# Masking the wrong side of the diagonal on TensorE in the outer key tiles of a decayed attention

**Trace summary.** How to read it: one execution, slowest core, us unless ns; L and a number is a source line. 1 busy time by engine, 2 the same in 40 slices (tenths; PEclk the granted TensorE clock), 3 DMA queues, 4 the chain that set the end, 5 groups by cost and what they waited for, 6 DMA issues and landing times.

```text
span 670.0 us, 11614 instructions
## 1 busy us (share of the span) xinstructions
PE 553.7 (83%) x4048; PEld 223.2 (33%) x4048; DVE 528.5 (79%) x1791; ACT 356.6 (53%) x444; POOL 268.8 (40%) x284
## 2 busy tenths in 40 slices
PE   3357988789998998898989999899888888888835
PEld 1211323243333433433344334333343334322322
DVE  3669769988888988888898978898879888875334
ACT  2430456556654665566555665466556655547611
POOL 4000136016744476247813773449422322224131
PEclk9975679988997999899997999799989999889958
DMA  3474833553153232634074406333443400100000
GB/s 93 135 163 114 227 84 80 178 112 74 25 187 82 66 95 94 170 73 96 2 233 100 86 14 197 87 79 69 144 110 65 95 2 2 33 2 18 1 16 16
DMA packets 54266, 58.94 MB, mean 88 GB/s; under 512 B 6592, under 2 KB 41472, under 8 KB 54208
## 3 DMA queue, kind: packets, MB, share of 16 engines
q1 hardware_dynamic: 53648, 56.36, 32.5%
q0 software_dynamic: 560, 1.84, 0.9%
HBM read 30.26 MB, written 27.26 MB: 86 GB/s over the span
## 4 chain that ended last, share of the span: by engine, by line
PE 56%; DVE 30%; SPq 4%; DMA 3%; issue 3%; ACT 3%; POOL 1%; DVEq 0%; POOLq 0%
PE o_acc L465 17%; DVE max_junk L707 16%; PE rowscore L454 10%; PE work L517 7%; PE work L480 5%; PE work L521 4%; PE score L420 3%; PE score L440 2%; DVE score L696 2%; SPq L307 2%; PE score L425 2%; DVE stats L667 2%; PE work L496 2%; PE work L511 2%; DVE hid L751 1%
## 5 line engine op out<-in xcount | busy, mean ns | idle before, releaser
L707 DVE CUSTOM_DVE_ANT_0 max_junk<-rowscore,fix_row 128x512 bf16<-128x512 f32 x512 | 335.4, 683 | 46.5 <-PE rowscore L454 44.0
L585 ACT ACTIVATE probs<-score 128x1024 f32<-128x1024 f32 x256 | 262.0, 1024 | 185.0 <-PE score L440 181.9
L454 PE MATMUL rowscore<-k_op,q_op 48*128 48x512 bf16 x512 | 171.9, 417 | 53.0 <-DVE row_max L707 45.6
L833 POOL TENSOR_TENSOR rstd<-rstd,minus_half 128x4 f32<-128x4 f32 x32 | 32.6, 1019 | 315.8 <-DVE rstd L689 315.8
L465 PE MATMUL o_acc<-probs,v_op 128*32 128x512 f32 x1024 | 147.2, 649 | 1.1 <-ACT probs L585 1.1
L696 DVE TENSOR_TENSOR score<-score,fix_key 128x256 f32<-128x256 f32 x256 | 108.8, 425 | 10.1 <-PE score L429 10.0
L454 PEld LDWEIGHTS rowscore<-k_op,q_op 48*128 48x128 bf16 x512 | 40.7, 94 | 226.9 <-DVE row_max L707 171.7
L440 PE MATMUL score<-q_op,shift_rows 50*128 50x128 bf16 x512 | 76.8, 229 | 4.6 <-DVE score L696 4.6
L429 PE MATMUL score<-q_op,k_op 48*128 48x128 bf16 x512 | 75.9, 226 | 0.0
L420 PE MATMUL score<-q_op,k_op 50*128 50x256 bf16 (+2 forms) x384 | 70.7, 286 | 1.6 <-DMA q_op<-neg_max 1.4
L425 PE MATMUL score<-q_op,k_op 50*128 50x256 bf16 (+2 forms) x384 | 66.1, 280 | 0.0
(11 more groups left out here) (116 smaller groups left out, 613.8 us busy)
## 6 DMA issues: line engine op xcount, KB each, us to landing
qk_rows<-parts SPq DMA_DIRECT2D x32, 384.0 KB, 3.3
q_op<-qk_rows SPq DMA_DIRECT2D x64, 192.0 KB, 3.9
k_op<-qk_rows SPq DMA_DIRECT2D x64, 192.0 KB, 4.7
qk_rows<-parts SPq DMA_DIRECT2D x32, 256.0 KB, 3.4
qk_rows<-parts SPq DMA_DIRECT2D x32, 128.0 KB, 3.2
x_in<-L_attn_x SPq DMA_DIRECT2D x8, 256.0 KB, 2.8
q_op<-neg_max SPq DMA_DIRECT2D x128, 4.0 KB
x_res<-L_attn_x SPq DMA_DIRECT2D x8, 256.0 KB, 4.7
```

Of the source, the lines that this page charges most:

```text
L454: pe.matmul(rowscore[:, e, :], q_op[batch][rows, FORM_A, h, P * qt:P * qt + P], k_op[batch][rows, KEY_A, h, :], start=True, stop=True).the ...
L585: nc.scalar.activation(probs[:, n % 4], score[:, n % 2], ACT.Exp, scale=SCORE_SCALE).then_inc(exp_done, 1)
L707: nc.vector.tensor_tensor_reduce(out=max_junk[:, e, :], in0=rowscore[:, e, :], in1=fix_row[:, first:first + S], scale=1.0, scalar=-3.0e38, ...
L833: nc.gpsimd.tensor_tensor(rstd[which][:], rstd[which][:], minus_half[:], ALU.pow).then_inc(root_ready[which], 1)
```

**Starting point.**

| | us |
|---|---|
| median of 3 runs (lowest to highest) | 672.83 (670.4 to 674.73) |
| the profiled execution | 671.91 |
| its span in the profile | 670.0 |
| PE busy (matmuls) | 553.7 (83%) |
| DVE busy | 528.5 (79%) |
| ACT busy | 356.6 (53%) |
| POOL busy | 268.8 (40%) |
| mean granted TensorE clock | 0.908 of full speed |

**Task.**

```python
x = layernorm(x)                                  # (8, 512, 128), 16 heads of 8 channels
q, k, v = x @ W_q, x @ W_k, x @ W_v
latent = (k + v) @ W_down_kv
k_rec, v_rec = heads(latent @ W_up_k), heads(latent @ W_up_v)
scores = einsum('bhqd,bhkd->bhqk', heads(q), k_rec) / sqrt(128)
scores = scores * exp(-0.01 * abs(t[:, None] - t[None, :]))
attn = softmax(scores, axis=-1)
out = einsum('bhqk,bhkd->bhqd', attn, v_rec) @ W_o
# then x + layernorm(out), a SiLU-gated feed-forward of 384 channels, and again x + layernorm
```

**Patch.** For the first and the last tile of keys the correction on VectorE is left out. There the form-A product with the row maximum covers the diagonal block too, and a product of a unit matrix with a constant triangle of -1e30 is added, so that the wrong side becomes zero after the exponential. The form-B products of these diagonal blocks are gathered in a ninth step of each head group: four blocks of 128 queries for both halves of the heads, each with its own triangle, one more exponential of 128x1024, and one more addition to `o_acc`, in blocks of 128 queries. The two inner tiles of keys keep `fix` and `shift`. A phase has 36 steps; row maxima run 17 steps ahead, two or one in a step, and all jobs have new places.

```diff
 J = HID // P
 HG = 4
 NG = H // HG
-SLOTS = 2 * T * NG
-GS = SLOTS // NG
+MASKED = (0, 3)
+GS = 2 * T + 1
+SLOTS = GS * NG
+SUMS = T + 1
+FIXES = 2 * (T - len(MASKED))
+TILES = (2, 2, 1, 2, 2, 1, 2, 2, 2)
...
+EXCLUDED = -1e30
...
-PRE = ((7.5, "xT", 0), (9, "q", 0), (12.5, "k", 0))
-NEXT = ((6.5, "v", 0), (25, "maxT", 4))
-ATT = ((2, "maxT", 1), (10, "maxT", 2), (13.5, "oT", 0), (18.5, "oT", 1), (19.5, "maxT", 3), (30.5, "oT", 2))
-POST = ((0.5, "oT", 3), (1.5, "aT", 0), (5, "y", 0), (14, "x1T", 0), (16, "gate", 0), (17, "gate", 1), (20, "up", 0),
-        (21, "gate", 2), (22, "up", 1), (23.5, "up", 2),
-        (24.5, "down", 0), (27.5, "down", 1), (29, "down", 2), (29.5, "down", 3))
-
-READ = {"oT": 1.25, "gate": 1.25, "up": 1, "maxT": 1, "down": 2}
-X_SUMS, X_MOMENTS, X_APPLY = 1, 2.25, 2
-Y_SUMS, Y_MOMENTS, Y_APPLY, RESIDUAL = 6.5, 7, 8, 8
-X1_SUMS, X1_MOMENTS, X1_APPLY = 12, 13, 13
-F_MOMENTS, F_APPLY, FINAL = 31.5, 31, 31
-PARTS = ((9, "form", 0), (11, "first", 0), (14, "rest", 0), (15, "form", 1), (16, "first", 1), (18, "rest", 1),
-         (19, "second", 0), (23, "second", 1), (24, "third", 0), (27, "third", 1))
-LEAD = 14
-MAX_TILES = 2
+PRE = ((6.5, 'xT', 0), (7.0, 'q', 0), (10.0, 'k', 0))
+NEXT = ((28.5, 'maxT', 4), (35.5, 'v', 0))
+ATT = ((4.0, 'maxT', 1), (12.5, 'maxT', 2), (16.5, 'oT', 0), (20.5, 'oT', 1), (21.5, 'maxT', 3), (34.5, 'oT', 2))
+POST = ((0.5, 'oT', 3), (1.5, 'aT', 0), (3.5, 'y', 0), (17.0, 'x1T', 0), (18, 'gate', 0), (19, 'gate', 1), (22, 'up', 0), (23, 'gate', 2), (24.0, 'up', 1), (25.0, 'up', 2), (28.0, 'down', 0), (30.0, 'down', 1), (32.0, 'down', 2), (33.5, 'down', 3))
+
+READ = {'oT': 1.25, 'gate': 0.25, 'up': 1, 'maxT': 1.25, 'down': 2}
+X_SUMS, X_MOMENTS, X_APPLY = 0, 0, 3
+Y_SUMS, Y_MOMENTS, Y_APPLY, RESIDUAL = 7.0, 8.0, 14, 15
+X1_SUMS, X1_MOMENTS, X1_APPLY = 15.0, 15.25, 16
+F_MOMENTS, F_APPLY, FINAL = 35.5, 35, 35
+PARTS = ((11, 'form', 0), (13, 'first', 0), (15, 'form', 1), (16, 'rest', 0), (17, 'first', 1), (20, 'rest', 1), (21, 'second', 0), (25, 'second', 1), (32, 'third', 0), (33, 'third', 1))
+LEAD = 17
...
-    g, first = (n + LEAD) // GS, (n + LEAD) % GS * MAX_TILES
+    g, m = (n + LEAD) // GS, (n + LEAD) % GS
     _, nxt, att, _ = runs(p)
     if not (nxt if g >= NG else att):
         return g, ()
-    return g, range(first, first + MAX_TILES)
+    return g, range(sum(TILES[:m]), sum(TILES[:m + 1]))
+
+
+def block_of(n):
+
+    m = n % GS
+    return (None, None) if m == 2 * T else (m // 2, m % 2)
+
+
+def is_fixed(n):
+
+    kt, _ = block_of(n)
+    return kt is not None and kt not in MASKED
+
+
+def fix_number(p, n):
+
+    return (NG * p + n // GS) * FIXES + len([m for m in range(n % GS + 1) if is_fixed(m)])
+
+
+def sum_number(p, n):
+
+    return (NG * p + n // GS) * SUMS + n % GS // 2 + 1
...
+        unit = sb("unit", [P, P], BF16)
+        other_side = sb("other_side", [P, 2, P], BF16)
...
+            def exclude(n, cols, side_b):
+
+                for e in range(2):
+                    mm = pe.matmul(score[:, n % 2, e, cols], unit[:], other_side[:, side_b, :],
+                                   start=False, stop=True, skip_group_check=True)
+                return mm
+
             def scores(n):
 
-                g, kt, pair = n // GS, n % GS // 2, n % 2
+                g, (kt, pair) = n // GS, block_of(n)
                 if n % GS == 0:
                     pe.wait_ge(max_in, 16 * DMAS_MAX * (p * NG + g + 1))
                 wait(pe, exp_done, SLOTS * p + n - 1)
+                if kt is None:
+                    for i in range(2 * len(MASKED)):
+                        h, t, cols = 2 * g + i // len(MASKED), MASKED[i % len(MASKED)], slice(P * i, P * i + P)
+                        keys = slice(P * t, P * t + P)
+                        for e in range(2):
+                            rows = side(e, ALL_ROWS)
+                            pe.matmul(score[:, n % 2, e, cols], k_op[par][rows, KEY_B, h, keys],
+                                      q_op[par][rows, FORM_B, h, keys], start=True, stop=False, skip_group_check=True)
+                        mm = exclude(n, cols, 1)
+                    mm.then_inc(shifted, 1)
+                    return
                 h = 2 * g + pair
                 keys = slice(P * kt, P * kt + P)
-                after, before = slice(P * kt + P, S), slice(0, P * kt)
-                if kt < T - 1:
-                    for e in range(2):
-                        rows = side(e, ALL_ROWS)
-                        pe.matmul(score[:, n % 2, e, after], k_op[par][rows, KEY_A, h, keys],
-                                  q_op[par][rows, FORM_A, h, after], start=True, stop=True, skip_group_check=True)
+                after, before = slice(P * kt + (P if is_fixed(n) else 0), S), slice(0, P * kt)
                 if kt > 0:
                     for e in range(2):
                         rows = side(e, ALL_ROWS)
                         pe.matmul(score[:, n % 2, e, before], k_op[par][rows, KEY_B, h, keys],
                                   q_op[par][rows, FORM_B, h, before], start=True, stop=True, skip_group_check=True)
+                if after.start < S:
+                    for e in range(2):
+                        rows = side(e, ALL_ROWS)
+                        pe.matmul(score[:, n % 2, e, after], k_op[par][rows, KEY_A, h, keys],
+                                  q_op[par][rows, FORM_A, h, after], start=True, stop=is_fixed(n), skip_group_check=True)
+                if not is_fixed(n):
+                    exclude(n, keys, 0).then_inc(shifted, 1)
+                    return
                 for e in range(2):
                     rows = side(e, ROWS)
                     mm = pe.matmul(score[:, n % 2, e, keys], k_op[par][rows, KEY_A, h, keys],
 
             def shift(n):
 
-                g, kt, pair = n // GS, n % GS // 2, n % 2
-                pe.wait_ge(fixed, SLOTS * p + n + 1)
+                g, (kt, pair) = n // GS, block_of(n)
+                pe.wait_ge(fixed, fix_number(p, n))
...
             def weighted(n):
 
                 v = v_op[par] if n >= 0 else v_op[nxt]
-                g, kt = n % SLOTS // GS, n % GS // 2
-                pe.wait_ge(exp_done, SLOTS * p + n + 2)
+                g, (kt, _) = n % SLOTS // GS, block_of(n)
+                pe.wait_ge(exp_done, SLOTS * p + n + (1 if kt is None else 2))
                 if kt == 0:
                     wait(pe, o_copied, NG * p + g)
-                for i in range(HG):
-                    mm = pe.matmul(o_acc[32 * i:32 * i + 32, :], v[:, kt, g * HG + i, :],
-                                   probs[:, (n + i // 2) % 4, i % 2, :], start=kt == 0, stop=kt == T - 1)
+                if kt is None:
+                    for j, t in enumerate(MASKED):
+                        queries = slice(P * t, P * t + P)
+                        for i in range(HG):
+                            first = P * (len(MASKED) * (i // 2) + j)
+                            mm = pe.matmul(o_acc[32 * i:32 * i + 32, queries], v[:, t, g * HG + i, :],
+                                           probs[:, n % 4, i % 2, first:first + P], start=False, stop=True,
+                                           skip_group_check=True)
+                else:
+                    for i in range(HG):
+                        mm = pe.matmul(o_acc[32 * i:32 * i + 32, :], v[:, kt, g * HG + i, :],
+                                       probs[:, (n + i // 2) % 4, i % 2, :], start=kt == 0, stop=kt == T - 1,
+                                       skip_group_check=True)
                 mm.then_inc(pv_done, 1)
...
                 pe.wait_ge(turned_copied, 3)
+                pe.wait_ge(masks_ready, 3)
             if att:
                 scores(0)
             row_scores(0, 0)
             for n in range(SLOTS):
 
                 row_scores(n, 1)
-                if att:
+                if att and is_fixed(n):
                     shift(n)
-                    if n + 1 < SLOTS:
-                        scores(n + 1)
-                if n % 2 == 0 and (att if n else post):
+                if att and n + 1 < SLOTS:
+                    scores(n + 1)
+                if n % GS == 0 and (att if n else post):
+                    weighted(n - 1)
+                elif att and n % GS and n % GS % 2 == 0:
                     weighted(n - 2)
                 for kind, i in jobs_of(p, n):
...
                     act.wait_ge(shifted, SLOTS * p + n + 1)
-                    wait(act, pv_done, SLOTS // 2 * p + n // 2 - 1)
+                    wait(act, pv_done, sum_number(p, n - 4) if n >= 4 else sum_number(p - 1, n - 4 + SLOTS))
                     nc.scalar.activation(probs[:, n % 4], score[:, n % 2], ACT.Exp,
                                          scale=SCORE_SCALE).then_inc(exp_done, 1)
...
             def fix(n):
 
-                kt = n % GS // 2
-                dve.wait_ge(score_ready, SLOTS * p + n + 1)
+                kt, _ = block_of(n)
+                dve.wait_ge(score_ready, fix_number(p, n))
```

(20 more changed lines are left out.)

**Forecast.** VectorE and TensorE both set the pace, then TensorE alone: a head group falls from 17.9 to about 17.1 us, 0.85 us less times 32, about 27 us off, giving 646 us, 8 in 10 between 622 and 674.

**Outcome.** Change in run time: +1.1%.

The changed kernel takes 677.59 us (median of 4 runs, 675.12 to 681.63) against 671.64 us for the kernel before (4 runs): a ratio of 1.0113, 95% interval 1.007 to 1.0156. It is slower by about 1%.

The account below looks back on a forecast made before the run.

Parts of the forecast that it names:

- the price of TensorE's added work: On TensorE, ninth step and exclusions together add 1.6 us per head group, 51 us in all.
- the score products and exclusions of the ninth step: On TensorE, eight score products and eight exclusions of 128 columns take an estimated 0.9 us per head group.
- The ninth addition to `o_acc`: On TensorE, the ninth `weighted`, two rounds of a quarter of the columns, takes at least 0.5 us per head group.
- the exclusions of the four outer steps: On TensorE, exclusions in place of shifts in four steps add 0.2 us together per head group.
- The sum of TensorE's busy time: TensorE's shown busy time rises from 16.2 to 17.8 us per head group, drained time included.
- The prediction's case for the other side: TensorE's busy time is real, no VectorE time returns: group 18.4 us, kernel about 688 us; slower by over 1%, chance 0.15.
- how much of this would vanish in idle time: In the full pipeline, part of TensorE's drained time can be filled, so a group takes about 17.1 us, not 17.8.
- 97 us of weight loads waiting for VectorE: TensorE's row-score weight loads stood 97 of 350 us waiting for VectorE; a part of this can be filled.
- Leaving out VectorE's corrections: On VectorE, four of eight corrections of 0.425 us go: 1.7 us per group, 54 us over 32 groups.
- the round trips: In the steps without correction, the trip from TensorE to VectorE and back goes too; no size given.
- VectorE's busy time: In the full pipeline, VectorE falls from 15.5 to about 13.8 us per head group.
- The bound did move to TensorE: In the full pipeline the bound moves from VectorE to TensorE, with a head group of about 17.1 us.

**Why the prediction was wrong.**

The forecast was 646 us, about 27 us faster; the change made the kernel 6 us slower, 677.59 against 671.64 us.

**The main cause** is the form of the exclusions. Each is a product over all 128 contraction rows of the array, placed between score products that use the two halves of 64 rows side by side. In the trace the two forms do not overlap: a block of one score pair and one exclusion pair repeats every 0.38 us. With each exclusion product made of two over 64 rows, with the same sums, the block repeats every 0.17 to 0.18 us and the kernel takes 650.05 us, 27.5 us less than the changed one. Without exclusions it takes 636.76 us (one run). So of the 41 us that the exclusions cost, some 25 to 27 are the change between forms (the kernel before took 669.2 us beside the one with halves, 2.4 us less than beside the changed one), and the rest is the products themselves. The Trainium skill says, in TensorEngine Tiling (Array Packing), Key Properties: "Changing tiling mode (not just tile) drains the TensorE". The starts of the products, 0.38 against 0.17 us per block, agree with it. Whether it is such a drain or only the weight loads that start late was not separated.

**The step that failed** is the price of TensorE's added work. The prediction put it at 1.6 us per head group. Of these, 0.9 us were for the score products and exclusions of the ninth step, an estimate for which it names no row and which has no term for a change between forms. The trace shows 1.51 us from the first of these products (312.74 us) to the next other product (314.25). The ninth addition to `o_acc` was put at 0.5 us or more and shows 0.57:

```profile
318.25 0.64 PE L516 MATMUL o_acc<-probs,v_op 128*32 128x128 f32 x16
318.82 1.12 PE L574 MATMUL work<-x1n_t,wffn 128*128 128x512 f32 x2
```

All additions together come to 2.45 us per group: TensorE is busy 17.88 us of a group in the changed kernel (68.23 of 70 us), and 15.43 us in the kernel before with its outer corrections left out (63.24 of 70), both at a granted clock of 1.00. That leaves about 0.4 us for the exclusions of the four outer steps, which were put at 0.2. With the exclusions made over 64 rows TensorE is busy 16.8 us of a group of 17.37 (67.79 of 70), so the additions come to 1.4 us there, and the price of 1.6 would have been enough.

The sum of TensorE's busy time, 16.2 and 1.6 to 17.8 us per group, agrees with the measured 17.88 by luck: at full clock the work of before takes 15.43 us and not 16.2, and the additions take 2.45 and not 1.6. The prediction's case for the other side, a group of 18.4 us, is as near the measured 18.34, but it has no VectorE time coming back, and that is not what the runs show.

**The second fault** is how much of this would vanish in idle time. From 17.8 us busy the prediction went down to a group of 17.1, since it read 97 us of weight loads waiting for VectorE as room that TensorE could fill. The products that belong to these weight loads waited only 25 us in the same stretch of the kernel before:

```profile
L454 PE MATMUL rowscore<-k_op,q_op 48*128 48x512 bf16 x311 | 98.6, 400 | 25.4 <-DVE row_max L707 24.5
```

TensorE's own idle time was 6.63 us in 70, 1.7 us per group, and the changed kernel still has 1.77 in 70, 0.46 per group: 1.2 us were filled, no more, and the 0.46 us come on top of the 17.88. A weight load that waits ahead of time is not an idle TensorE, since the product of another step runs meanwhile.

**What was right, and how far.** Leaving out VectorE's corrections does bring time: alone, with TensorE's work as it was, it brings 24 us (646.57 us, ratio 0.9667 [0.9597, 0.9736]) and a head group of 17.08 us. That this is just the 17.1 us that the prediction gave for the whole change, additions included, is chance. And most of the gain came another way than by the round trips: the kernel before runs through most of the first three steps of each full phase at a granted clock of 0.50 (281 to 287 us, in a phase whose first three steps last from 279.0 to 288.0), and without the outer corrections the clock stays at 1.00. Of the 3.4 us by which a full phase got shorter, 2.4 lie in these three steps and 1.1 in the other 29. TensorE's idle time per group stayed as it was, 1.70 and 1.65 us. The prediction has no term for the clock. Nor did VectorE's busy time fall to the 13.8 us per group that it gave, but to 14.3: corrections of 54 us were left out, and the busy time fell by 37, since part of a correction's time overlaps the operations beside it.

**The bound did move to TensorE, but not wholly.** In the changed kernel TensorE is busy 68.2 of 70 us, VectorE 54.6. Still, VectorE work put back into the steps that lost it, 71.5 us of an operation that nobody waits for, brought the kernel to 712.64 us, 35 us more. Part of that is a lower clock, but in a phase at a granted clock of 1.00 a group still takes 19.1 us against 18.34. Each engine goes through its list in order, and the row scores and row maxima hand two buffers back and forth, so time added on either one can be passed on in part even where that engine shows a fifth of its time free. That it goes this way is argued and was not tested.

**The redrawn places** are not the cause: with the old places carried over to the 36 steps the kernel takes 690.4 us, 13 us more.

**What to carry to other kernels.**

Work moved from one engine to another that is 90% busy is not free: add it to the receiver in the form that it will have among its neighbours, and let the receiver's own idle time, not the waits of its weight loads, be all that can absorb it. On TensorE, take costs from the distances of starts, and give an added product the same split of the array as the products beside it, even if that makes two products out of one; here this turned a loss of 1% into a gain of 2.7% (interval 1.8 to 3.7%). Cut a mean clock below 1.00 into short windows before putting a gain down to the work that was removed: here 0.95 was one stretch per phase at half speed, and its end was most of what the removal brought.

**What the runs showed of the hardware.**

- A pair of products over 128 rows between pairs over 64 rows costs 0.38 us per block; two pairs over 64 rows in its place, of the same 128 columns, 0.17 to 0.18 us. In the changed kernel the weight loads of the exclusions stood 28.6 us in 350 with nothing else named; in halves, with twice as many loads, all their idle time came to 11.6 us.
- With TensorE busy 63.4 of 70 us the mean granted clock was 0.95 in the kernel before, and 1.00 with 63.2 of 70 busy once VectorE's outer corrections were gone. The 0.95 is one stretch per phase at 0.50 (1.2 GHz) with the rest at 1.00 (2.4 GHz). In the 6.5 us before one such fall (274 to 280.5 us) TensorE was busy 5.26 us, with waits of 0.71 and 0.51 us for VectorE; at the same place of the phase without the outer corrections it was busy 5.78 us and the clock did not fall. It had a mean of 0.88 in one stretch with a VectorE operation added to the changed kernel. The runs do not show the rule behind this.
- A VectorE product of 128x224 with both sources in SBUF took 386 ns in the median and up to 2209 ns, while the correction of 128x256 in PSUM kept to 425 ns on average. Of the 128 such products, the 75 that met no GpSimd instruction took 373 to 390 ns, and each of the 23 that took over 450 ns ran beside one. The Trainium skill, GPSIMD Engine Reference, Specifications, says that VectorE operations with two SBUF inputs contend with GpSimd for a shared interface; these times agree with it, but no run changed GpSimd's work to test it.
